# A state-space scan with four PSUM banks for decays, one bank for y and three for side work

### What does this kernel compute?

```python
xz = jnp.einsum('bsd,ed->bse', xn, in_proj_w)
x_in, z = jnp.split(xz, 2, axis=-1)
...
u = jax.nn.silu(...)          # causal convolution of x_in, 4 taps
dt_r, B, C = jnp.split(jnp.einsum('bsd,ed->bse', u, x_proj_w), [DT_RANK, DT_RANK + N], axis=-1)
dt = jax.nn.softplus(jnp.einsum('bsr,dr->bsd', dt_r, dt_proj_w) + dt_proj_b)
A = -jnp.exp(A_log)

def step(h, inp):
    dt_t, B_t, C_t, u_t = inp
    dA = jnp.exp(dt_t[:, :, None] * A)
    h = h * dA + (dt_t * u_t)[:, :, None] * B_t[:, None, :]
    y = jnp.einsum('bdn,bn->bd', h, C_t)
    return (h, y)
...
y = jnp.transpose(ys, (1, 0, 2)) + u * D_param
y = y * jax.nn.silu(z)
return jnp.einsum('bsd,ed->bse', y, out_proj_w)
```

### Which lines change?

The units of a chunk form eight pairs. Five pairs (D) are now read out by VectorE and three (G) by GpSimd, instead of four and four. The decays have a ring of four PSUM banks; the scan of a D pair writes its state over its decays, and such a bank is free again after the readout. The decay of a sequence's first token, which was a column set to zero once, now comes from a `dt` of 1e30 there. y has one bank instead of two, side work three instead of two. `dt` stays in its side bank; `du` is computed from there, and ScalarE copies `dt` to SBUF behind it. `nmr`, a small product of the normalization, moves from VectorE to ScalarE. The first half of `yzF` is doubled, and the slots of all side work are set anew.

```diff
+KINDS = "GDGDDGDD"
+D_ACC = [6, 10, 11, 15, 17]
+G_ACC = [7, 12, 17]
+G_LAG = 3
...
-TD_LAG, TP_LAG = 4, 7
-DMM_AT = [60, 14, 30, 46]
-YZ_AT = [22, 38, 54, 70]
-YT_AT = [24, 40, 56, 72]
-YF_AFTER = 3
+YZ_AT = [18, 34, 50, 66]
+YT_AT = [20, 36, 52, 68]
+YF_AT = [22, 38, 54, 70]
+DMM_AT = [6, 22, 38, 54]
...
-    bank = [ctx.enter_context(nc.psum_tensor(f"side{i}", [P, 512], F32)) for i in range(2)]
-    dA = [ctx.enter_context(nc.psum_tensor(f"dA{i}", [P, 2, GB, P], F32)) for i in range(2)]
-    hP = ctx.enter_context(nc.psum_tensor("hP", [P, 2, 2, GT], F32))
-    Y = [ctx.enter_context(nc.psum_tensor(f"Y{i}", [P, GB, 2 * P], F32)) for i in range(2)]
+    bank = [ctx.enter_context(nc.psum_tensor(f"side{i}", [P, 512], F32)) for i in range(BANKS)]
+
+    dA = ctx.enter_context(nc.psum_tensor("dA", [P, A_RING, 2, GT], F32))
+    Y = ctx.enter_context(nc.psum_tensor("Y", [P, GB, 2 * P], F32))
...
+    def bank_freed(eng, g, q):
+
+        old, go = (q - A_RING, g) if q >= A_RING else (q - A_RING + UNITS, g - 1)
+        j, p = old // NST, old % NST // 2
+        if KINDS[p] == "D":
+            wait(eng, hcD_done, go * 4 * ND + (j * ND + D_PAIRS.index(p) + 1))
+        else:
+            wait(eng, scan_done, go * UNITS + (old + 1))
...
         def skip_term(g, j, par):
 
-            wait(pe, yzf_done, g * 4 + (j - 1))
+            wait(pe, yzf_done, g * 4 + j)
...
+        def copy_dt(j, src, own):
+
+            wait(act, du_done, own * 4 + (j + 1))
+            wait(act, dA_ready, own * UNITS + 16 * (j - 1))
+            act.activation(dt[j % 2][:, :, :].rearrange("p e (b t) -> p (e b) t", b=GB)[:, :, 1:P],
+                           src[:, :].rearrange("p (e t) -> p e t", t=P)[:, :, 1:P], ACT.Copy).then_inc(dtc_done, 1)
...
                 if inside(at, 0):
-                    wait(act, scan_done, g * UNITS + (q - 1))
+                    bank_freed(act, g, q)
...
-        def readout(g, i):
-
-            n, k = 4 * (i % 4), i % 4
-            wait(dve, scan_done, g * UNITS + (4 * i + 2))
-            wait(dve, c_loaded[k], 16 * g + 16)
-            wait(dve, yD_done, g * BLOCKS + (i - 1))
-            dve.tensor_tensor(hC[i % 2][:, :, :, :], hP[:, :, :, :],
+        def readout(g, j, m):
+
+            p, i = D_PAIRS[m], j * ND + m
+            n, k = 2 * p, 2 * p % A_RING
+            wait(dve, scan_done, g * UNITS + (16 * j + n + 2))
+            if j == 0:
+                wait(dve, c_loaded[p // 2], 16 * g + 16)
+            wait(dve, yD_done, g * 4 * ND + (i - C_RING + 1))
+            dve.tensor_tensor(hC[i % C_RING][:, :, :, :], dA[:, k:k + 2, :, :],
                               bc[:, 1, n:n + 2, :].unsqueeze(2).broadcast_to([P, 2, 2, GT]), ALU.mult).then_inc(hcD_done, 1)
...
             elif kind == "DT":
-                wait(dve, dA_ready, own * UNITS + 16 * (j - 1))
-                dve.scalar_tensor_tensor(dt[j % 2][:, :, :].rearrange("p e t -> p (e t)"), src[:, :], 0.0, t[:, :],
-                                         ALU.max, ALU.add).then_inc(dt_done, 1)
+                dve.scalar_tensor_tensor(src[:, :], src[:, :], 0.0, t[:, :], ALU.max, ALU.add).then_inc(dt_done, 1)
                 wait(dve, dt_done, own * 4 + (j + 1))
                 wait(dve, dbu_ready, own * PAIRS + 8 * (j - 1))
-                dve.tensor_tensor(du[j % 2][:, :, :], dt[j % 2][:, :, :], u[par][:, 2 * j:2 * j + 2, :], ALU.mult).then_inc(du_done, 1)
+                dve.tensor_tensor(du[j % 2][:, :, :].rearrange("p e t -> p (e t)"), src[:, :],
+                                  u[par][:, 2 * j:2 * j + 2, :].rearrange("p e t -> p (e t)"), ALU.mult).then_inc(du_done, 1)
...
-                    out = hP[:, r, :, :] if r < 2 else hS[i % 2][:, r - 2, :, :]
+                    p, half = n // 2, n % 2
+                    if KINDS[p] == "D":
+                        out = dA[:, q % A_RING, :, :]
+                    else:
...
+                        out = hS[i % 2][:, half, :, :]
...
-                    if r == 2:
-                        readout(g, i)
+                    if KINDS[p] == "D" and half == 1:
+                        readout(g, j, D_PAIRS.index(p))
```

More of the change, by code:

```diff
@@ L39, in sp_wait @@
     sp.nop(nofuse=True)
-SIDE = [
[L48 to L52, removed]
+KINDS = "GDGDDGDD"
+D_PAIRS = [p for p, kind in enumerate(KINDS) if kind == "D"]
+G_PAIRS = [p for p, kind in enumerate(KINDS) if kind == "G"]
+ND, NGP = len(D_PAIRS), len(G_PAIRS)
+D_ACC = [6, 10, 11, 15, 17]
+G_ACC = [7, 12, 17]
+G_LAG = 3
+SIDE = [
+    ("Z", 0, 0, [0, 0, 2, 2]),
+    ("DT", 1, 0, [2]),
+    ("Z", 1, 0, [3, 4, 5, 5]),
+    ("XI", 2, 1, [7, 8, 8, 9]),
+    ("O", 0, -1, [9, 10, 12, 13, 13, 14, 14, 15]),
+    ("CV", 1, 1, [16, 16, 18, 18]),
     ("DT", 2, 0, [18]),
-    ("O", 1, -1, [18, 19, 20, 21, 21, 22, 23, 24]),
-    ("CV", 1, 1, [25, 26, 27, 28]),
-    ("XI", 3, 1, [29, 30, 30, 32]),
+    ("XI", 3, 1, [19, 20, 20, 21]),
+    ("O", 1, -1, [24, 24, 25, 25, 26, 27, 28, 29]),
+    ("CV", 2, 1, [29, 30, 30, 32]),
     ("DT", 3, 0, [33]),
[L58 to L68, removed]
+    ("CV", 3, 1, [33, 34, 34, 35]),
+    ("Z", 2, 0, [37, 37, 39, 40]),
+    ("Z", 3, 0, [40, 41, 41, 42]),
+    ("XP", 0, 1, [44, 45, 45, 46]),
+    ("XN", 0, 2, [48]),
+    ("XN", 1, 2, [48]),
+    ("DT", 0, 1, [50]),
+    ("XI", 0, 2, [51, 52, 52, 53]),
+    ("XI", 1, 2, [55, 56, 56, 57]),
+    ("CV", 0, 2, [57, 58, 59, 60]),
 ]
+BANKS = 3
 SIGS = ("Z", "CV", "DT")
@@ L74 @@
 A_AFTER = {"Z": 2, "CV": 2, "DT": 2, "XN": 2, "XI": 2, "XP": 2}
-D_AFTER = {"Z": 4, "CV": 4, "DT": 4, "O": 3}
+DT_COPY = 6
+D_AFTER = {"Z": 4, "CV": 4, "DT": 4, "O": 2}
 G_AFTER = {"O": 4}
-TD_LAG, TP_LAG = 4, 7
-DMM_AT = [60, 14, 30, 46]
-YZ_AT = [22, 38, 54, 70]
-YT_AT = [24, 40, 56, 72]
-YF_AFTER = 3
-Q_STATS, Q_AGGR, Q_RSTD, Q_NMR, Q_XHAT = 40, 41, 43, 45, 47
-H_RING = 2
+YZ_AT = [18, 34, 50, 66]
+YT_AT = [20, 36, 52, 68]
+YF_AT = [22, 38, 54, 70]
+DMM_AT = [6, 22, 38, 54]
+Q_STATS, Q_AGGR, Q_RSTD, Q_NMR, Q_XHAT = 34, 35, 38, 40, 42
 B_RING = 4
+A_RING = 4
+C_RING = 4
 PAIRS = UNITS // 2
-BLOCKS = UNITS // 4
+FAR = 1e30
 def mamba(nc, ctx, NG, W, C, io):
@@ L111, in mamba @@
     dbu = [sb(f"dbu{i}", [P, 2, 2, GT]) for i in range(B_RING)]
-    hS = [sb(f"hS{i}", [P, 2, 2, GT]) for i in range(H_RING)]
-    hC = [sb(f"hC{i}", [P, 2, 2, GT]) for i in range(2)]
+    hS = [sb(f"hS{i}", [P, 2, 2, GT]) for i in range(2)]
+    hC = [sb(f"hC{i}", [P, 2, 2, GT]) for i in range(C_RING)]
     zs = sb("zs", [P, GB, D])
     yz = sb("yz", [P, GB, 2 * P])
-    yzF = sb("yzF", [P, KI, GB, P])
+    yzF = [[sb(f"yzF{j}{i}", [P, 2, GB, P]) for i in range(2 if j < 2 else 1)] for j in range(4)]
     gb = sb("gb", [P, D])
     xres = sb("xres", [P, D])
-    bank = [ctx.enter_context(nc.psum_tensor(f"side{i}", [P, 512], F32)) for i in range(2)]
-    dA = [ctx.enter_context(nc.psum_tensor(f"dA{i}", [P, 2, GB, P], F32)) for i in range(2)]
-    hP = ctx.enter_context(nc.psum_tensor("hP", [P, 2, 2, GT], F32))
-    Y = [ctx.enter_context(nc.psum_tensor(f"Y{i}", [P, GB, 2 * P], F32)) for i in range(2)]
+    bank = [ctx.enter_context(nc.psum_tensor(f"side{i}", [P, 512], F32)) for i in range(BANKS)]
+    dA = ctx.enter_context(nc.psum_tensor("dA", [P, A_RING, 2, GT], F32))
+    Y = ctx.enter_context(nc.psum_tensor("Y", [P, GB, 2 * P], F32))
     x_loaded, xres_loaded, gate_loaded, x1_stored, b_stored = (
@@ L132, in mamba @@
         sem(n) for n in ("init_done", "dA_ready", "dbu_ready", "scan_done", "hcD_done", "hcP_done", "yD_done", "yP_done"))
-    bn_done, stats_done, lnv_done, rstd_done, nmr_done, xhat_done = (
-        sem(n) for n in ("bn_done", "stats_done", "lnv_done", "rstd_done", "nmr_done", "xhat_done"))
+    bn_done, stats_done, lnv_done, rstd_done, neg_done, nmr_done, xhat_done = (
+        sem(n) for n in ("bn_done", "stats_done", "lnv_done", "rstd_done", "neg_done", "nmr_done", "xhat_done"))
     filled = {k: sem("filled_" + k) for k in PARTS}
@@ L142, in mamba @@
     step0, step1, sig_done = ({k: sem(f"{s}_{k}") for k in SIGS} for s in ("step0", "step1", "sig"))
-    du_done, dmm_done, yz_done, yt_done, yzf_done, x1_done = (
-        sem(n) for n in ("du_done", "dmm_done", "yz_done", "yt_done", "yzf_done", "x1_done"))
+    du_done, dtc_done, dmm_done, yz_done, yt_done, yzf_done, x1_done = (
+        sem(n) for n in ("du_done", "dtc_done", "dmm_done", "yz_done", "yt_done", "yzf_done", "x1_done"))
     PER_GROUP = {"Z": 4, "XN": 2, "XI": 4, "CV": 4, "XP": 1, "DT": 4, "O": 2}
-    EMPTIED = {"Z": zs_done, "XN": xn_done, "XI": xin_done, "CV": u_done, "XP": xd_done, "DT": dt_done, "O": og_done}
+    EMPTIED = {"Z": zs_done, "XN": xn_done, "XI": xin_done, "CV": u_done, "XP": xd_done, "DT": dtc_done, "O": og_done}
     def nth(kind, j, g):
@@ L168, in mamba, with earlier @@
     sig_base = {at: sum(len(sigs_at(i)) for i in range(FIRST, at)) for at in range(FIRST, NG + 1)}
-    def two_before(c, at, g, listed):
+    def earlier(back, c, at, g, listed):
         own = listed(at)
[L173 to L181, removed]
```

(112 more changed lines are left out.)

40 lines of the change are left out of this document (20 added, 20 removed).

### What does the profiler show before the change?

The page is one execution under the profiler, slowest core; times in us unless marked ns, Lnnn a source line. Parts: engine busy times, 40 slices in busy tenths (PEclk is TensorE's granted clock), DMA queues, the critical chain, the costliest instruction groups (busy, mean ns, idle before and its releaser), DMA issues. The chain is left out here.

```text
span 5382.1 us, 76067 instructions
## 1 busy us (share of the span) xinstructions
PE 4575.1 (85%) x21856; PEld 3258.1 (61%) x21856; DVE 4403.6 (82%) x5107; ACT 3074.0 (57%) x7269; POOL 3960.2 (74%) x1861
## 2 busy tenths in 40 slices
PE   7888888888888888888788888888876999999998
PEld 4666666666666666666566666666654655656564
DVE  3998999998988989999999899999995666566564
ACT  2666666666666666666666666666663333333332
POOL 1999999999998989999889999899895222222222
PEclk9999999999999999999999999999987999999999
DMA  4111111111111111111111111111111111111111
GB/s 178 40 48 52 50 50 48 48 48 64 58 60 50 48 49 48 54 50 49 48 48 48 49 64 56 54 58 48 44 44 66 39 51 38 51 38 51 51 38 41
DMA packets 118008, 284.89 MB, mean 53 GB/s; under 512 B 15905, under 2 KB 21281, under 8 KB 117090
## 3 DMA queue, kind: packets, MB, share of 16 engines
q1 hardware_dynamic: 117602, 280.13, 15.8%
HBM read 245.35 MB, written 34.73 MB: 52 GB/s over the span
## 5 line engine op out<-in xcount | busy, mean ns | idle before, releaser
L594 POOL TENSOR_TENSOR dbu<-du,bc 128x1024 f32<-128x1024 f32 x1024 | 2404.3, 2365 | 237.1 <-DVE du L533 232.6
L373 ACT ACTIVATE dA<-dt,c_A 128x254 f32<-128x254 f32 x4096 | 1799.6, 467 | 1068.9 <-DVE hS L558 879.7
L603 POOL TENSOR_TENSOR hS<-hS,bc 128x1024 f32<-128x1024 f32 x512 | 1218.7, 2380 | 214.4 <-DVE hS L558 214.2
L558 DVE TENSOR_TENSOR_SCAN hP<-dA,dbu 128x512 f32<-128x512 f32 x1024 | 1220.0, 1212 | 190.2 <-ACT dA L373 170.3
L558 DVE TENSOR_TENSOR_SCAN hS<-dA,dbu 128x512 f32<-128x512 f32 x1024 | 1243.2, 1214 | 152.4 <-PE Y L259 70.1
L259 PEld LDWEIGHTS Y<-c_ident,hS 128*128 128x128 f32 x4096 | 521.7, 152 | 277.4 <-POOL hS L603 134.7
L259 PE MATMUL Y<-c_ident,hS 128*128 128x128 f32 x4096 | 592.9, 293 | 92.9 <-POOL hS L603 92.7
L259 PEld LDWEIGHTS Y<-c_ident,hC 128*128 128x128 f32 x4096 | 508.1, 149 | 214.9 <-issue 133.8
L303 PE MATMUL side<-c_out_w,yzF 128*128 128x512 f32 x1024 | 529.4, 632 | 126.7 <-DVE gb L518 125.9
L259 PE MATMUL Y<-c_ident,hC 128*128 128x128 f32 x4096 | 568.0, 285 | 74.8 <-DVE hC L495 47.0
L315 PE MATMUL side<-xnF,c_in_w 128*128 128x256 f32 x2048 | 531.4, 401 | 109.9 <-DVE dt L529 53.5
(11 more groups left out here) (122 smaller groups left out, 5946.4 us busy)
## 6 DMA issues: line engine op xcount, KB each, us to landing
bc<-b_scratch SPq DMA_DIRECT2D x256, 512.0 KB, 4.3
x_in<-in_x SPq DMA_DIRECT2D x32, 512.0 KB, 5.4
gb<-gate_scratch SPq DMA_DIRECT2D x64, 256.0 KB, 3.8
xres<-in_x SPq DMA_DIRECT2D x64, 256.0 KB, 2.9
x_scratch<-xres SPq DMA_DIRECT2D x64, 256.0 KB, 2.0
p_x_in<-x_scratch SPq DMA_DIRECT2D x32, 512.0 KB, 3.9
p_xr<-x_scratch SPq DMA_DIRECT2D x32, 512.0 KB, 4.1
out<-p_xr SPq DMA_DIRECT2D x32, 512.0 KB, 3.0
```

The source lines that it names most:

```text
L373: last = act.activation(dA[q % 2][:, e, :, 1:P], dt[j % 2][:, e, :].rearrange("p (b t) -> p b t", b=GB)[:, :, 1:P], ACT.Exp, scale=C["A"][ ...
L558: dve.tensor_tensor_scan(out.rearrange("p e t -> p (e t)"), dA[q % 2][:, :, :, :].rearrange("p e b t -> p (e b t)"), dbu[(q // 2) % B_RING ...
L594: gps.tensor_tensor(dbu[p % B_RING][:, :, :, :], du[j % 2][:, :, :].unsqueeze(1).broadcast_to([P, 2, 2, GT]), bc[:, 0, n:n + 2, :].unsquee ...
L603: gps.tensor_tensor(h, h, bc[:, 1, n:n + 2, :].unsqueeze(2).broadcast_to([P, 2, 2, GT]), ALU.mult).then_inc(hcP_done, 1)
```

### How fast was the old version?

| | |
|---|---|
| time, median of 3 runs | 5376.13 us (5340.29 to 5383.85) |
| the profiled execution's own time | 5383.9 us |
| its span in the profile | 5382.1 us |
| TensorE (PE) busy, whole span | 4575.1 us (85%) |
| VectorE (DVE) busy | 4403.6 us (82%) |
| GpSimd (POOL) busy | 3960.2 us (74%) |
| ScalarE (ACT) busy | 3074.0 us (57%) |
| granted TensorE clock, mean | 0.946 |

### What was predicted before the run?

VectorE was taken as the tightest engine, with its work about unchanged; 245 us less waiting for decays against 60 us for gates gave net 185 us less, from 5,376 to 5,190 us, range 5,080 to 5,360.

### What happened to the run time?

Faster: a run takes 3.2% less time than it did.

The changed kernel takes 5,196.85 us (5,188.54 to 5,199.41, 4 runs) against 5,358.21 us of the kernel before in the same comparison: a ratio of 0.9683, 95% interval 0.9644 to 0.9723. It is 3.2% faster by that ratio; the two medians alone differ by 161 us, 3.0%. (Runs that a disturbance lengthened are left out of all ratios here.)

A forecast was written before the change was run, and what follows sets the result against it.

The forecast's parts named there:

- VectorE's work hardly changes: In each group: readouts add 4.8 us, du saves 4.7, nmr 1.4, lost overlap cancels nmr; sum about nothing.
- the waits for decays vanish nearly whole, 245 us: Scans' waits for ScalarE's decays: 61 us per 1,000 vanish nearly whole with four banks, 245 us over 4,000.
- Half a microsecond for each of 128 gates, 60 us: Gating with the single y bank comes one unit after the last accumulation, instead of three; charged 60 us.
- The way to the other side: One-y-bank chain across four engines: VectorE waits 3 us at 128 gates, 384 us, time about 5,500; slower by over 1%: 0.11.
- scans waited for TensorE's accumulations: Scans' idle time, read as 15.7 us per 1,000; three side banks and an earlier dt help TensorE, no gain sized.
- The step that failed is GpSimd's: GpSimd gives up four of 16 readouts, 9.5 us a group, and stops being as tight as VectorE; no gain sized.
- The readout right behind its own scan: Each VectorE readout waits for the scan just before it, losing part of neighbours' overlap; set to cancel nmr's 1.4 us a group.

### Why was the prediction right, and where it was off?

Main cause. The kernel became 3.2% faster mainly because ScalarE can make decays up to four units ahead of the scan instead of two. VectorE's waits for decays fell from 238.8 to 58.5 us, while its work stayed nearly the same. With the four banks kept and one wait added that holds ScalarE to two units ahead, the kernel took 5,330.10 us, 133 of the 161 us given back, and the waits were at 204.3 us. The converse: with VectorE's work cut by 211 us in the kernel before (`du` from PSUM, `nmr` on ScalarE) and only two decay banks, the kernel took 5,323.75 us, 0.75% faster than before, and the waits for decays rose to 413.7 us. So without the lead most of that relief turned into waiting. Part of the longer waits may come from the 78.6 us of work that ScalarE took over in that kernel; this was not separated.

Point by point:

- That VectorE's work hardly changes was right. Busy time fell by 50.6 us. The readouts added 170.6 us (predicted 4.8 us in each of 32 groups, 154 us), `du` took off 182.4 us (predicted 4.7 us a group, 150 us; the 1,000 us that were read had a `du` of 1,860 ns, the whole span one of 2,116 ns), and `nmr` took off 42.9 us.
- That the waits for decays vanish nearly whole, 245 us, was the right mechanism with a size too large. The whole span held 238.8 us of them, less than the 245 us scaled up from 1,000 us, and 180 us went.
- Half a microsecond for each of 128 gates, 60 us, charged for the single y bank, was another term that was mis-sized. VectorE's idle time in front of the gating went from 3.6 to 13.3 us, 0.1 us a gate. The chain through one y bank falls on TensorE, which waits for ScalarE's copy of y before the skip term (104.6 us, 0.0 before); that it had room for this is argued from its idle time (123.77 of 1,000 us from 1,500 to 2,500 us) and was not tested. The way to the other side that the prediction priced at 3 us a gate did not show.
- The 70.1 us in which scans waited for TensorE's accumulations went as well. The prediction read that wait and then gave it no number of its own. It was neither the lead nor the split: with the lead held to two units these waits stay away, and with four pairs each they are 1.0 us. Which of the new slots, the third side bank or the longer ring of VectorE's readouts (`hC`) removed them was not tried.
- The step that failed is GpSimd's. The prediction took GpSimd for a limit almost as tight as VectorE, which the 5:3 split relieves, and gave this no number. With four pairs each and the rest of the change kept, the kernel took 5,095.34 us, 0.9492 of before. With five to three, and GpSimd's readouts one pair earlier as they are in that kernel, it took 5,188.86 us. So the split costs some 93 us. At four to four GpSimd is busy 984.63 of 1,000 us and VectorE's scans wait 88.9 us for it over the whole span (27.8 us at five to three). But VectorE has 146.5 us less to do (4,353.0 to 4,206.5), and in all its idle time rises by only 41.8 us. In the kernel before, GpSimd's 80.2 us of idle time per 1,000 were waits for VectorE: 48.4 us in front of its readouts ended on scans and 31.8 us in front of `dbu` on `du`, while the scans waited 1.5 us for `dbu`. What GpSimd did cost VectorE lay elsewhere, in the busy time of `du` (last section).
- The readout right behind its own scan costs more than the prediction let it, when it set it against `nmr`. After, a scan that starts at 2015.37 and lasts 1.22 us is followed by its readout at 2016.71, 0.12 us behind its end. Before, a readout starts at 2016.82, 0.07 us ahead of the end of the scan in front of it (2015.67 and 1.22 us), because it waits for an older one. Over 640 readouts the gaps are 64.7 us, 0.10 us each; with the lost overlap of 0.07 us each (an estimate from that one pair) it is about 110 us, against 42.9 us for `nmr`.
- Two smaller waits of VectorE grew that the prediction did not have: the scans' for `dbu`, from 5.2 to 27.8 us, and 33.6 us in front of the product `u`, for which the profile shows no cause.

The total of 5,190 us lay 7 us from the measured 5,197 us partly by luck. It started from 5,376 us, and the kernel before took 5,358 us in the comparison, so the forecast fall was 185 us and the measured one 161. And the larger errors nearly cancel: too much gain from the decays (65 us) and too little cost for the readout's gap (about 65 us) on one side, too much cost for the gates (50 us) and no gain from TensorE's 70 us on the other.

How much each part is worth, undone alone in the changed kernel: lead 133 us (5,330.10 us with the added wait), `du` from PSUM 70 us (5,267.15 us with the operand in SBUF), 5:3 split minus 93 to 101 us (5,095.34 us with four pairs each). Together that is some 105 of 161 us. What is left is `nmr`, the slots, the third side bank and the single y bank; they were not measured one by one, and the parts need not add.

### What carries over to other kernels?

When two engines hand tiles to each other in turn and both stand idle for the other, as ScalarE's decays (about 1,070 us idle) and VectorE's scans (239 us) here, a deeper ring can be worth more than less work on either: here 211 us less work on VectorE gave 40 us with the two-bank ring, and up to two more units of lead gave 133 us. Before moving work off an engine with a high busy share, look at what ends its idle time: an engine that waits for the bottleneck has room, however full it looks. And give a product of two operands that would both lie in SBUF one operand from PSUM, or another engine, where GpSimd works without a pause.

### What did the runs show of the hardware?

A VectorE product with both inputs in SBUF does not run beside GpSimd's products. The timeline of the kernel before shows a long case (start, duration); the longest of the 128 took 9.67 us:

```profile
1675.81 0.68 DVE L529 SCALAR_TENSOR_TENSOR dt<-side,tmp 128x512 f32<-128x512 f32 x1
1676.52 8.01 DVE L533 TENSOR_TENSOR du<-dt,u 128x512 f32<-128x512 f32 x1
...
1677.01 2.36 POOL L603 TENSOR_TENSOR hS<-hS,bc 128x1024 f32<-128x1024 f32 x1
1679.33 4.64 POOL L594 TENSOR_TENSOR dbu<-du,bc 128x1024 f32<-128x1024 f32 x2
...
1684.45 1.21 DVE L558 TENSOR_TENSOR_SCAN hS<-dA,dbu 128x512 f32<-128x512 f32 x1
...
1685.69 0.48 ACT L373 ACTIVATE dA<-dt,c_A 128x254 f32<-128x254 f32 x1 [6.83 <-DVE hS L558]
```

`du` is counted as busy for 8.01 us, and takes 0.69 us where GpSimd is idle. It ends 0.56 us after the last of GpSimd's three instructions (1683.97), and ScalarE waits 6.83 us for the scan behind it. Of the 128 products `du` of that execution 96 overlap an instruction of GpSimd, and each of them ends 0.54 to 0.57 us after the end of one; the other 32 took 0.69 us each. With one operand in PSUM the same product took 691 ns on average over 128, and with only that operand moved back to SBUF 1,590 ns. GpSimd's own `dbu` then took 2,415 ns instead of 2,360. So a busy share can hold waiting: 182 us of VectorE's busy time before were such.

The Trainium skill, "SBUF — State Buffer", section "Who interferes with whom", states that "a DVE instruction with two SBUF inputs contends with a GpSimd instruction that reads SBUF", and that one with at most one SBUF input, outside the 2-port perf modes, does not. The traces agree, with 1,590 against 691 ns. The same page of the Trainium skill, section "SBUF: two separate sides", has whichever of the two starts first get the shared port pair for its whole instruction, while the other blocks. The trace of `du` agrees, with its end 0.54 to 0.57 us behind the end of a GpSimd instruction. But the wait can go on past one instruction: with `du` from PSUM alone in the kernel before, `nmr`, a product of 128 x 2 elements, stood for 5.42 us, over the rest of one GpSimd instruction and two whole ones of 2.34 us behind it.

A further finding: a scan that writes over its own input in PSUM costs nothing extra, 1,215 ns against 1,212 ns into another bank.
